# Accumulating transposes that form S + S^T in PSUM, and a new order of VectorE and ScalarE in the turn

**Trace summary.** The page is one execution under the profiler, slowest core; times in us unless marked ns, Lnnn a source line. Parts: engine busy times, 40 slices in busy tenths (PEclk is TensorE's granted clock), DMA queues, the critical chain, the costliest instruction groups (busy, mean ns, idle before and its releaser), DMA issues.

```text
span 1121.4 us, 19305 instructions
## 1 busy us (share of the span) xinstructions
PE 1087.6 (97%) x7152; PEld 985.7 (88%) x7152; DVE 907.4 (81%) x2700; ACT 607.2 (54%) x1150; POOL 75.2 (7%) x139
## 2 busy tenths in 40 slices
PE   7899999999999999999999999999999999999995
PEld 5788999899998989999999999999999999889974
DVE  4767888888887898888889888888988887888764
ACT  3545555565645566555655655565555555565531
POOL 0000000000000000000000000000000000000000
PEclk9899999999999999999999999999999999999997
DMA  7001222012122102222210121122022222012101
GB/s 236 20 12 22 60 60 60 17 44 60 60 60 59 45 17 59 59 60 60 60 47 17 56 60 59 60 59 43 19 59 59 60 60 59 18 43 60 41 29 48
DMA packets 39277, 58.55 MB, mean 52 GB/s; under 512 B 12048, under 2 KB 12560, under 8 KB 39184
## 3 DMA queue, kind: packets, MB, share of 16 engines
q1 hardware_dynamic: 39184, 57.31, 18.5%
HBM read 40.37 MB, written 16.92 MB: 51 GB/s over the span
## 4 chain that ended last, share of the span: by engine, by line
PE 77%; DVE 10%; ACT 6%; DMA 5%; issue 1%; POOL 0%; SPq 0%; DVEq 0%; POOLq 0%
PE bank L312 19%; PE bank L314 19%; PE bank L313 18%; PE bank L335 5%; PE bank L336 5%; PE bank L337 5%; DMA k_rows<-k_scratch 3%; PE bank L345 2%; PE bank L355 2%; PE bank L384 2%; DMA k_scratch<-qk 1%; DVE stats L778 1%; ACT pw_hi L565 1%; PE bank L402 1%; ACT t_hi L580 1%
## 5 line engine op out<-in xcount | busy, mean ns | idle before, releaser
L335 PE MATMUL bank<-gt_hi,pw_hi 128*128 128x258 f32 x512 | 145.9, 285 | 6.8 <-DVE pw_lo L773 6.8
L337 PE MATMUL bank<-gt_hi,pw_lo 128*128 128x258 f32 x512 | 145.3, 284 | 0.0
L336 PE MATMUL bank<-gt_lo,pw_hi 128*128 128x258 f32 x512 | 145.2, 284 | 0.0
L773 DVE TENSOR_TENSOR t_lo<-bank,t_hi 128x512 fp32r<-128x512 f32 x128 | 88.1, 689 | 34.2 <-ACT t_hi L580 33.2
L580 ACT CAST v_hi<-bank 128x512 fp32r<-128x512 f32 x64 | 37.6, 587 | 143.8 <-PE bank L314 143.8
L569 ACT ACTIVATE yt<-bank,rinv_col 128x256 f32<-128x256 f32 x128 | 53.4, 471 | 110.3 <-DVE rinv_col L842 110.3
L335 PEld LDWEIGHTS bank<-gt_hi,pw_hi 128*128 128x128 f32 x512 | 97.6, 191 | 8.4 <-DVE t_lo L773 4.2
L312 PE MATMUL bank<-t_hi,h2t_hi 128*128 128x512 f32 x256 | 102.4, 400 | 2.1 <-DVE t_lo L773 2.1
L312 PE MATMUL bank<-m_hi,h2t_hi 128*128 128x512 f32 x256 | 103.5, 404 | 0.0
L538 ACT ACTIVATE h<-xt,shift,rstd 128x512 f32<-128x512 f32 x128 | 97.2, 810 | 11.4 <-DVE shift L803 10.3
L314 PE MATMUL bank<-m_hi,h2t_lo 128*128 128x512 f32 x256 | 101.1, 395 | 0.0
(11 more groups left out here) (146 smaller groups left out, 3065.4 us busy)
## 6 DMA issues: line engine op xcount, KB each, us to landing
xt<-in_x SPq DMA_DIRECT2D x32, 512.0 KB, 6.9
out_x<-result SPq DMA_DIRECT2D x31, 512.0 KB, 6.0
k_rows<-k_scratch SPq DMA_DIRECT2D x32, 320.0 KB, 3.9
stage_b<-norm_scratch SPq DMA_DIRECT2D x32, 256.0 KB, 5.0
stage_a<-in_wl SPq DMA_DIRECT2D x4, 256.0 KB, 3.7
stage_b<-in_wg SPq DMA_DIRECT2D x1, 1024.0 KB, 8.5
xt<-in_wv SPq DMA_DIRECT2D x1, 512.0 KB, 8.0
result<-in_wv SPq DMA_DIRECT2D x1, 512.0 KB, 8.3
```

Source lines behind the costliest of these rows:

```text
L335: nc.tensor.matmul(dst, pw_hi[:, j, ms], gt_hi[:, j, :], start=(j == 0), stop=False)
L336: nc.tensor.matmul(dst, pw_hi[:, j, ms], gt_lo[:, j, :], start=False, stop=False)
L337: last = nc.tensor.matmul(dst, pw_lo[:, j, ms], gt_hi[:, j, :], start=False, stop=(j == FT - 1))
L773: nc.vector.tensor_tensor(dst, src, f(hi), ALU.subtract).then_inc(done, 1)
```

**Timings so far.**

| | before |
|---|---|
| time, median of 3 (lowest to highest) | 1125.7 us (1124.71 to 1125.71) |
| profiled execution, its time and its span | 1123.14 us, 1121.4 us |
| TensorE matmul busy | 1087.6 us, 97% |
| TensorE weight load busy | 985.7 us, 88% |
| VectorE busy | 907.4 us, 81% |
| ScalarE busy | 607.2 us, 54% |
| GpSimd busy | 75.2 us, 7% |
| granted clock of TensorE, mean | 0.99 |
| chain that ended last, by engine | PE 77%, DVE 10%, ACT 6%, DMA 5% |

**Reference program.**

```python
h = relu(layernorm(x))                                     # first layer: graph attention over the 512 columns
scores = leaky(q[:, None, :] + k[:, :, None])              # q = wq . h, k = wk . h
out = einsum('oc,bcm->bom', adj, einsum('bcn,bmn->bcm', h, softmax(scores))) + bm
x = x + relu(out)
h = relu(layernorm(x))                                     # second layer: two similarity kernels over the 256 rows
z_l, z_g = h @ W_lang.T, h @ W_grav.T
A_l = max(zn_l @ zn_l.T, 0) * not_eye                      # zn_l: rows of z_l over their norms
A_g = exp(-(|z_g_i|^2 + |z_g_j|^2 - 2 z_g_i . z_g_j) / (2 sigma^2)) * not_eye
K = w * row_normalised(A_l * adj) + (1 - w) * row_normalised(A_g * adj)
x = x + (K @ (h @ W_V.T)) @ W_O.T
```

**Patch.** TensorE's transposes of S now accumulate onto the S that their banks already hold, so that the banks hold S + S^T. VectorE's addition, its SBUF tile and its semaphore are gone; the norms and the similarity kernels read the banks, and the next half_gram waits until the kernels have read them. In the turn, VectorE has `kernels` ahead of low_tg and the first norm's statistics behind the first two reciprocals, minus_mean_rstd behind the fourth, and row_coefs with a split-off scale_kg ahead of low_h. ScalarE sorts the norms between the two halves of high_pw, has distance_kernel ahead of all four scale_y, and normalises a after them; high_h and low_h go by halves.

```diff
@@ -143,7 +143,12 @@
         kt_hi = sb("kt_hi", [P, RT, C], f32r)
         kt_lo = sb("kt_lo", [P, RT, C], f32r)
 
-        bank = [ctx.enter_context(nc.psum_tensor(f"bank{i}", [P, 512], f32)) for i in range(8)]
+        def ps(name, shape):
+            return ctx.enter_context(nc.psum_tensor(name, shape, f32))
+
+        low_banks = [ps(f"bank{i}", [P, 512]) for i in range(5)]
+        gram = ps("gram", [P, RT, 2 * C])
+        bank = low_banks + [gram[:, r, :] for r in range(RT)] + [ps("bank7", [P, 512])]
         GT_BANK = [4, 7, 1, 0]
         U_BANK = [2, 3, 5, 6]
         M_BANK = [0, 1, 5, 6]
@@ -171,7 +176,7 @@
             return t[:, d, :, :].rearrange("p k c -> p (k c)")
 
 
-        s_rows, gram = stage_a[:, 0:RT, :], stage_a[:, RT:2 * RT, :]
+        s_rows = stage_a[:, 0:RT, :]
 
 
 
@@ -198,7 +203,7 @@
             stats2 aggr2 var2 rstd2 shift2 h2_done h2t_done h2t_hi_done h2t_lo_done
             tl_done tl_hi_done tl_lo_done tg_done tg_hi_done tg_lo_done
             wv_hi_done wv_lo_done wo_hi_done wo_lo_done
-            s_done s_copied s_turned gram_done sq_done guard_done norms_done norm_out norm_in norms_sorted
+            s_done s_copied s_turned sq_done guard_done norms_done norm_out norm_in norms_sorted
             al_done dist_done dist2_done ag_done kl_done kg_done scale_done deg_done
             deg_guard_done deg_inv_done row_coef_done kg_scaled_done k_done
             kt_done kt_hi_done kt_lo_done v_done v_hi_done v_lo_done out_done added""".split()
@@ -316,7 +321,7 @@
 
             def adj_h(c, tiles):
 
-                pe.wait_ge(s.h_hi_done, c.n + 1)
+                pe.wait_ge(s.h_hi_done, RT * (c.n + 1))
                 pe.wait_ge(s.h_lo_done, RT * (c.n + 1))
                 for j in tiles:
                     js = slice(j * P, (j + 1) * P)
@@ -381,8 +386,9 @@
                             pe.wait_ge(s.s_copied, RT * b.n + m + 1)
                         for k in range(2):
                             at = k * C + m * P
-                            last = nc.tensor.transpose(bank[S_BANK[r]][:, at:at + P],
-                                                       s_rows[:, m, k * C + r * P:k * C + (r + 1) * P], ident[:, :])
+                            last = nc.tensor.matmul(bank[S_BANK[r]][:, at:at + P],
+                                                    s_rows[:, m, k * C + r * P:k * C + (r + 1) * P], ident[:, :],
+                                                    is_transpose=True, start=False, stop=True, skip_group_check=True)
                     last.then_inc(s.s_turned, 1)
 
             def values(b, r, first=0, end=FT):
@@ -474,6 +480,9 @@
                 pe.wait_ge(s.tg_lo_done, 2 * (b.n + 1))
                 if not finish:
                     pe.wait_ge(s.m_lo_done, FT)
+                if finish:
+                    pe.wait_ge(s.al_done, b.n)
+                    pe.wait_ge(s.dist_done, b.n)
                 half_gram(b, 0)
                 transpose_y(c)
                 half_gram(b, 1)
@@ -540,8 +551,9 @@
                                          scale=rstd[:, which, r:r + 1]).then_inc(done[1], 1)
 
             def high_h(a):
-                act.wait_ge(s.h_done, RT * (a.n + 1))
-                nc.scalar.copy(h_hi[:, :, :], h[:, :, :]).then_inc(s.h_hi_done, 1)
+                for r in range(RT):
+                    act.wait_ge(s.h_done, RT * a.n + r + 1)
+                    nc.scalar.copy(h_hi[:, r, :], h[:, r, :]).then_inc(s.h_hi_done, 1)
 
             def high_gt(c, first, end):
                 for j in range(first, end):
@@ -670,20 +682,17 @@
                 high_tl(b, 0)
                 high_pw(c, 0, 2)
                 high_tl(b, 1)
+                if finish:
+                    sort_norms(e)
                 high_pw(c, 2, FT)
-                if finish:
-                    sort_norms(e)
                 high_tg(b, 0)
                 high_tg(b, 1)
-                scale_y(c, 0)
-                scale_y(c, 1)
+                if finish:
+                    distance_kernel(e)
+                for m in range(FT):
+                    scale_y(c, m)
                 if norm0:
                     normalised(a, xt[a.x], (h, s.h_done), 0, s.shift1)
-                scale_y(c, 2)
-                scale_y(c, 3)
-                if finish:
-                    distance_kernel(e)
-                if norm0:
                     high_h(a)
                 copy_s(b, 0)
                 relu_y(c)
@@ -804,7 +813,7 @@
                                                in1=rstd[:, which, :], op0=ALU.mult, op1=ALU.mult).then_inc(shift_sem, 1)
 
             def low_h(a, r):
-                low(s.h_hi_done, a.n + 1, h_lo[:, r, :], h[:, r, :], h_hi[:, r, :], s.h_lo_done)
+                low(s.h_hi_done, RT * a.n + r + 1, h_lo[:, r, :], h[:, r, :], h_hi[:, r, :], s.h_lo_done)
 
             def low_gt(c, first, end):
                 for j in range(first, end):
@@ -853,16 +862,9 @@
                     low(s.h2t_hi_done, 2 * c.n + i + 1, two_tiles(h2t_lo[c.p], i), bank[H2T_BANK[i]][:, :],
                         two_tiles(h2t_hi[c.p], i), s.h2t_lo_done)
 
-            def add_transpose(b):
-
-                for r in range(RT):
-                    dve.wait_ge(s.s_turned, RT * b.n + r + 1)
-                    nc.vector.tensor_tensor(gram[:, r, :], bank[S_BANK[r]][:, :], s_rows[:, r, :],
-                                            ALU.add).then_inc(s.gram_done, 1)
-
             def squared_norms(b, k, sq, done):
 
-                dve.wait_ge(s.gram_done, RT * (b.n + 1))
+                dve.wait_ge(s.s_turned, RT * (b.n + 1))
                 for r in range(RT):
                     at = k * C + r * P
                     nc.vector.tensor_tensor_reduce(
@@ -916,12 +918,13 @@
                 nc.vector.tensor_tensor(row_coef[:, :, :], deg_inv[:, :, :], gate_coef[:, :, :],
                                         ALU.mult).then_inc(s.row_coef_done, 1)
 
-            def combine(b):
-
+            def scale_kg(b):
                 dve.wait_ge(s.row_coef_done, b.n + 1)
                 for r in range(RT):
                     nc.vector.tensor_scalar(dist[:, r, :], kg[:, r, :], row_coef[:, 1, r:r + 1], None,
                                             ALU.mult).then_inc(s.kg_scaled_done, 1)
+
+            def combine(b):
                 for r in range(RT):
                     dve.wait_ge(s.kg_scaled_done, RT * b.n + r + 1)
                     nc.vector.scalar_tensor_tensor(
@@ -1067,30 +1070,30 @@
                 weights_p(c, 0, FT)
                 low_tl(b, 1)
                 low_p(c, 0, FT)
-                if norm0:
-                    statistics1(a)
+                if finish:
+                    kernels(e)
                 low_tg(b, 0)
-                if norm0:
-                    aggregate1(a)
                 low_tg(b, 1)
-                if norm0:
-                    minus_mean_rstd(a, 0, s.rstd1, s.shift1)
                 invert_sum(c, 0)
                 invert_sum(c, 1)
-                if finish:
-                    kernels(e)
+                if norm0:
+                    statistics1(a)
+                    aggregate1(a)
                 invert_sum(c, 2)
+                if finish:
+                    masked_l(e)
                 invert_sum(c, 3)
-                if finish:
-                    masked_l(e)
+                if norm0:
+                    minus_mean_rstd(a, 0, s.rstd1, s.shift1)
                 if finish:
                     masked_g(e)
                     row_scales(e)
+                    row_coefs(e)
+                    scale_kg(e)
                 if norm0:
                     low_h(a, 0)
                     low_h(a, 1)
                 if finish:
-                    row_coefs(e)
                     combine(e)
                 residual(c)
                 statistics2(c)
@@ -1100,7 +1103,6 @@
                 if norm0:
                     low_gt(a, 0, 2)
                 minus_mean_rstd(c, 1, s.rstd2, s.shift2)
-                add_transpose(b)
                 if norm0:
                     low_gt(a, 2, FT)
                     top_q(a)
@@ -1135,6 +1137,7 @@
                 masked_g(b)
                 row_scales(b)
                 row_coefs(b)
+                scale_kg(b)
                 combine(b)
                 low_kt(b)
                 add_result(b, 0)
```

More of the change, by code:

```diff
@@ L672, in turn @@
                 high_tl(b, 1)
-                high_pw(c, 2, FT)
                 if finish:
                     sort_norms(e)
+                high_pw(c, 2, FT)
                 high_tg(b, 0)
                 high_tg(b, 1)
-                scale_y(c, 0)
-                scale_y(c, 1)
+                if finish:
+                    distance_kernel(e)
+                for m in range(FT):
+                    scale_y(c, m)
                 if norm0:
                     normalised(a, xt[a.x], (h, s.h_done), 0, s.shift1)
-                scale_y(c, 2)
-                scale_y(c, 3)
-                if finish:
```

(23 more changed lines are left out.)

**Predicted.** The prediction took TensorE to bound the steady turns. Savings of about 3.5 + 1 + 1 us in its waits, some 5.5 us or 0.5%, gave 1120.2 us, with a range of 1115.5 to 1125.3.

**Outcome.** Change in run time: -0.83%.

| | before | after |
|---|---|---|
| time, median (lowest to highest) | 1125.2 us (1122.16 to 1125.71), 4 runs | 1114.99 us (1114.55 to 1116.36), 4 runs |
| ratio to before, 95% interval | | 0.9917 (0.9897 to 0.9937) |
| profiled execution, its time and its span | 1123.14 us, 1121.4 us | 1114.65 us, 1112.9 us |
| VectorE busy | 907.4 us | 872.9 us |
| chain that ended last, TensorE's share and the DMAs' | 77%, 5% | 94%, 1% |

The kernel became faster by 0.6 to 1.0%. The medians are 10.2 us apart, where 5.5 were predicted, and the two profiled executions 8.5 us; what follows divides the 8.5.

A forecast was written before the change was run, and what follows sets the result against it.

The forecast's parts named there:

- TensorE bounds the turns: Steady turns, 60 to 1080 us: work taken off VectorE pays only by removing TensorE's recorded waits, about 8 us.
- Most of 3.9 us for pw_lo: TensorE's six waits for the attention weights' low part: k leaves 1.3 us earlier, so about 3.5 us should go.
- About 1 us each of the waits for h and h2t_lo: TensorE's waits for the norms' outputs, 2.0 and 1.8 us: residual and h2 come earlier, so perhaps half goes.
- The end of the run hardly moves: Tail of the run: little change, since the norms there are sorted only at 1104.04 us, behind ScalarE's v_hi.
- The rival, the fourth reciprocal behind the masking starves the transposes of yt: Inside each turn: a 0.3 us slip in 30 turns gives about 1135 us; chance of slower by over 0.2%: 0.09.

**Why the prediction was right in its direction and short in its size.**

**The main cause.** The addition of S and its transpose, 1.28 us on VectorE in each turn, stood ahead of the operation that sends k, which the attention needs, on its way through DRAM. k then had too little time, and the attention product on TensorE started late in eight of 28 turns, those in which k's trip, from the issue of its write to the landing of its read, took 6.7 to 7.7 us. With the addition still done but moved behind that operation, and so behind the second half of low_gt ahead of it, and nothing else changed, the kernel took 1117.53 us against 1122.34 (ratio 0.9955, 0.9941 to 0.997), and 28 turns took 914.24 us against 920.64, though single trips then took up to 8.0 us: the product now came 14.9 us after the write's issue, and 13.7 before. With the addition's time put back into the changed kernel, it took 1119.03 us ahead of that operation and 1115.01 us behind it: the same work, 4.0 us apart by its place. In one profiled execution of each, 1.0 us of that lies in the 28 turns; where the rest lies is not shown.

**TensorE bounds the turns: right.** After the change TensorE is busy for all of the 913.92 us of 28 turns, which took 920.64 us before. The late turns were all that could be had there, and either of two things alone gets most of these 6.72 us: the addition moved (6.40) or the addition gone in the old order (5.96). They take the same loss away and do not add up. The new order with the addition's time in its old place had 5.76 of them in its fastest execution of six, but by the medians it is only 3.3 us faster than before, where the addition moved is 4.8 and the addition gone 5.6.

**"Most of 3.9 us for pw_lo": right in its mechanism, too small in its size, and the step that failed.** pw_lo is the low part of the attention's weights, the last thing that the late product waits for; the prediction put the term at 3.5 us. The loss was 6.72 us in those 28 turns, 5.7 of it at these products. I read it from TensorE's idle time. The same 28 turns before show 3.92 us of idle and 2.80 us more of busy time for the same products (916.72 against 913.92): records of matmuls overlap, and a stall shows as idle only where it is longer than the overlap. In one late turn products of 0.28 us started every 0.12 us up to 987.25, and the late one at 988.61: 1.24 us late, of which 1.09 show as idle. The rows of the weight loads show more: just ahead of these products they waited 4.2 us for VectorE's t_lo and 1.0 us for nothing that the records name, 5.2 us in seven places. The prediction used none of this. The Trainium skill says in "Perfetto Trace Analysis", under "Tensor Engine Instruction (MATMUL, LD_WEIGHTS)", that the end of a matmul in a profile is estimated and not observed. The overlap of the records and those 2.80 us fit that.

**"About 1 us each of the waits for h and h2t_lo": wrong.** These are TensorE's waits for the first norm's output and for the low part of the second's. Both are single waits of the first two turns (2.0 and 1.8 us), where the pipeline fills, and both are as long after. A wait that occurs once is not shortened by slack in the other turns. That the similarity kernels no longer wait for their exponential is real (30.8 us of idle VectorE before it, 0.2 after), but this time became idle time elsewhere: ahead of the low part of the transposed kernel matrix it rose from 11.6 to 42.3 us. So these 2 us of the predicted 5.5 were not there, and it is luck that the sum came as near as it did to the 6.72 us of the turns: they made up for some of what the first term lacked.

**The end of the run hardly moves: right.** 80.81 us before, 81.14 after.

**The rival, the fourth reciprocal behind the masking starves the transposes of yt: did not come.** yt is the scaled result of the attention; after the change it ends 1.4 us before its transposes in each of the 28 turns. The small margin of 0.57 us that I took from before was one of a turn in which VectorE ran late; in undisturbed turns it was 1.15 us. The same misreading made me expect that the banks, held until the similarity kernels have read them, would cost 0.45 us a turn in the old order; with the accumulating transposes alone it was 0.03 us, and the kernel took 1116.71 us (ratio 0.9952, 0.9937 to 0.9967).

**What stays open.** 2.1 us of the 8.5 us in the span lie in the start, which no term of mine had. There the granted clock of TensorE was 0.50, its lower level of 1.2 GHz, for 3.4 us from 51.7 and again from 61.9 us before, each time soon after a wait of 1.8 us. After the change it waited 1.73 and 1.81 us at the same places and the clock stayed at 1.00, 2.4 GHz. In the kernel with only the addition moved the mean clock of 50 to 85 us was 0.90 too, and with only the accumulating transposes, whose order is that of before, 1.00, but there it fell once for 3.4 us from 85.6 us. So I do not put these 2.1 us down to the change. The profiled executions hold 8.5 of the 10.2 us between the medians; where the rest lies is not shown.

Why k's write takes longer in some turns has a strong candidate in the traces. Before, eight of the 28 writes took 2.7 to 4.0 us, six of them in late turns (in the two other late turns it was the read that took long, 5.1 and 5.8 us), and in each of these eight a transfer of 16 KB of instructions began 0.7 to 1.1 us after the write's issue; in no other did one begin so early behind it. After the change k's write left about 1.2 us earlier: in six of these eight turns the instructions' transfer began 2.3 to 3.1 us after it, and the write had landed in 1.4 to 2.0 us; in the other two no such transfer began behind it, and the write took 2.3 and 2.8 us. So the earlier write perhaps also escaped these transfers. No run varied this alone, and with the addition's time put back ahead one write landed in 1.4 us with such a transfer 1.1 us behind its issue.

**What to carry to other kernels.**

Where one engine is full, look for the turns in which it is not: compare the lengths of equal turns and the busy time of the same work, since idle rows alone can show too little (3.92 of 6.72 us here). Follow such a late turn back to the transfer that was late, and move work of the issuing engine from ahead of the transfer's start to behind it; here that is a move of one line, for 6.4 of the 6.72 us in the 28 turns. And take margins from a turn that ran undisturbed, since one that was late shows margins that it made itself.

**What the runs showed of the hardware.**

Accumulating transposes cost TensorE what overwriting ones did: 273 ns each in both, 256 of them, 33.6 us in all. The Trainium skill has transposes of 128x128 in bf16 at about 275 ns in one kernel's context ("TensorE: Matmul & The Clock Gate", "Part 4: PE-mode transpose"), and says that the output in PSUM needs a copy by VectorE after it. The 273 ns here, of fp32, lie near the first; the second is what this change goes without, since its readers take the sum from the banks. VectorE read the banks about as fast as SBUF: 683 and 680 ns for the two passes of the similarity kernels over 128x512 that read S + S^T, against 674 and 684.

A transfer of 2.5 KB to DRAM is not steady. From issue to landing, shortest, middle and longest of 32 writes of k, before and then after:

```profile
DMA to landing us min/median/max: 1.4/1.6/4.0
```

```profile
DMA to landing us min/median/max: 1.4/1.4/2.8
```

The Trainium skill ("DMA: Bandwidth & Descriptors", "Latency and other measured facts") gives the access to HBM as 0.2 us on average and 2 us at high load, and as the main part of a transfer's fixed time. A spread of that size is here; whether load made it, no run shows. In the kernel before, whose list left k no margin for the longest landings, eight of 28 turns paid for them.
